# Four lanes through a two-layer decoder: bias sums behind the local divisions on GpSimd, main weights behind the second lane's values, and new order tables

## The chip, the cores and the metric

The kernel runs on one core of a Trainium2 chip. The metric is the device time of one execution in microseconds; runs are given as a median with their lowest and highest. A measurement of this kernel tells a difference of about 0.2%, some 3 us, from none.

## What is computed

The input is 16 sequences of 128 tokens by 256 columns, and a context of the same size. Six blocks follow one another, each added to the stream `x`:

```
x = x + L0_attn(layernorm(x))    # 32 query heads on 8 key heads, width 64, rotary, window of 32 keys, sinks
x = x + L0_xattn(layernorm(x))   # 16 heads of 16 over the context (both parts of it), RMS-normed q and k
x = x + L0_ffn(layernorm(x))     # router over 64, top 8: scaled row plus mixed bias rows
x = x + L1_attn(layernorm(x))    # 32 query heads of 8 on 8 key heads, plus a memory read
x = x + L1_xattn(layernorm(x))   # retention; its scores are summed over the batch before abs and max
x = x + L1_ffn(layernorm(x))     # 8 experts, top 2, silu(gate) * up, then down
```

The sum over the batch in the fifth block means that all 16 sequences have to be through the fourth block before any goes on.

## The kernel before

The program has three parts. The **front** (to about 325 us) computes queries, keys and values of the first block and all that comes from the context, and stores them in memory (`q_kept`, `k_kept`, `v_kept`, `kT_kept`, `vp_kept`, `c_kept`). The **middle** (325 to 1273 us) takes the sequences through the first four blocks. The **end** does the retention block, sorts rows by expert and runs the experts.

The change is in the middle. Four *lanes* (`u` = 0 to 3) each have one set of buffers and one pair of PSUM banks, and each takes four sequences, one after another; a pass of a lane over one sequence is a *turn*. A turn is a chain of small *stages*, nearly all dependent on the one before, on TensorE (PE), VectorE (DVE), ScalarE (ACT) and GpSimd (POOL). Each engine's stages of all lanes are written out by hand in one string per engine (`TENSOR_ORDER`, `VECTOR_ORDER`, `SCALAR_ORDER`, `POOL_ORDER`, and `SYNC_ORDER` for the DMAs that SyncE, SP, issues); an entry `2:tr1` is stage `tr1` of lane 2. An engine takes its string strictly in that order: if a stage has to wait, everything behind it on that engine waits too. `in_order` walks a string and calls the functions. The strings of the second to fourth turn repeat one pattern of 160 PE entries.

Stages that the text speaks of, in the order of a lane's turn:

- `S0a`, `S0b` (PE): local scores; `s00`, `s01` (DVE, L1907 to L1910): maximum and difference; `e00`, `e01` (ACT, L1558): exponents; `l00`, `l01` (DVE, L1917 to L1919): sums and reciprocals; `n00`, `n01` (POOL, `normed0`, L1726): the local division, 128x1024 times the reciprocals.
- `T00`, `T01` (PE, L1245) transpose them; `h00`, `h01` (ACT, L1572), `t00`, `t01` (DVE, L1924) split them in two halves of 16 bits; `W0a`, `W0b` (PE) weight the values; `o00`, `o01` (ACT, L1576, L1577) copy out; `P0` (PE, 32 matmuls with `wo`) projects.
- `x0` (POOL, `bias0`, L1716): adds the row `BO` of biases to `xr`, the lane's copy of `x`. It waits for all of the lane's value and `x` loads. `a6` (DVE, L1929) adds `P0`'s result to `xr` and takes the variance; `rs1` (POOL, L1697, L1698) its inverse root; `n1` (DVE, L1899); `xb` (POOL, L1720) the next bias; `tr1`, `q1` (PE); `qf` (DVE, L1947); `rq` (ACT, L1587); `pq` (POOL, again L1697, L1698); `a7q` (DVE, L1951, L1937, L1938).
- `pk1`, `S1a`, `S1b`, `R1`, `U1a`, `U1b`, `pv1` (PE): the second block's attention, with `qT1`, `qR1` (ACT, L1591), `x1a`, `g1a`, `g1b`, `x1b` (ACT, L1566, L1568), the maxima `m10`, `m11` (DVE, L1957, L1964) and the low halves `y1a`, `y1b` (DVE, L1970). `a19` (DVE, L2017 to L2023) and `R3` belong to the fourth block, whose stages are built alike.

On SP, `q` of a lane is 12 DMAs, `v` is five, `x` and `kT` one each. `kT` waits for the lane's `W0b` (it loads into the values' buffer). `v` has two riders: `weights()`, seven DMAs with all matrices of the middle, `wo` (2 MB) among them, and `clear()`, which writes 19.5 MB of blank rows to `scratch` for the experts in ten DMAs. `clear()` goes behind lane 3's first values.

Of the kernel before, what the change touches and what calls it, by code (L numbers as in the profile page):

```python
# [75 lines left out]
0:S4a 2:tr2 3:U1b 2:rl 0:S4b 1:pk3 0:R3 1:mem 0:U3a 1:S3a 2:rwT 1:S3b 0:U3b 2:eb 3:pv1 1:S4a 0:pv3 1:S4b 0:U4a 2:tr3 1:R3
3:atr 0:U4b 2:qkv3 1:U3a 0:pv4 3:prj 1:U3b 2:pk3 0:tr4 2:mem 0:mx1 3:tr2 1:pv3 0:mx2 3:rl 2:S3a 1:U4a 0:S0a 2:S3b 3:rwT
1:U4b 3:eb 0:S0b 2:S4a 2:S4b 3:tr3 3:qkv3 2:R3 1:pv4 2:U3a 2:U3b 3:pk3 1:tr4 1:mx1 3:mem 1:mx2 2:pv3 3:S3a 0:T00 1:S0a 3:S3b
2:U4a 0:T01 3:S4a 2:U4b 1:S0b 3:S4b 3:R3 2:pv4 3:U3a 0:W0a 3:U3b 0:W0b 2:tr4 2:mx1 0:P0 2:mx2 3:pv3 1:T00 3:U4a 2:S0a 0:tr1
1:T01 3:U4b 0:q1 2:S0b 1:W0a 1:W0b 3:pv4 1:P0 3:tr4 0:pk1 3:mx1 2:T00 3:mx2 0:S1a 3:S0a 2:T01 0:S1b 1:tr1 1:q1 3:S0b 0:R1  # L80
2:W0a 0:U1a 2:W0b 1:pk1 0:U1b 2:P0 0:pv1 1:S1a 3:T00 0:atr 1:S1b 2:tr1 0:prj 3:T01 1:R1 2:q1 1:U1a 3:W0a 0:tr2 1:U1b 0:rl
3:W0b 2:pk1 0:rwT 3:P0 0:eb 1:pv1 2:S1a 3:tr1 1:atr 3:q1 1:prj 0:tr3 2:S1b 0:qkv3 3:pk1 2:R1 3:S1a 2:U1a 0:pk3 1:tr2 3:S1b
2:U1b 0:mem 1:rl 3:R1 0:S3a 3:U1a 2:pv1 0:S3b 1:rwT 3:U1b 1:eb 0:S4a 2:atr 2:prj 0:S4b 1:tr3 1:qkv3 0:R3 2:tr2 3:pv1 0:U3a
2:rl 1:pk3 0:U3b 3:atr 1:mem 2:rwT 1:S3a 2:eb 0:pv3 1:S3b 3:prj 0:U4a 1:S4a 2:tr3 0:U4b 2:qkv3 1:S4b 3:tr2 3:rl 1:R3 0:pv4
1:U3a 2:pk3 1:U3b 2:mem 0:tr4 2:S3a 0:mx1 1:pv3 0:mx2 2:S3b 1:U4a 3:rwT 0:S0a 3:eb 2:S4a 1:U4b 0:S0b 2:S4b 3:tr3 3:qkv3 2:R3
1:pv4 2:U3a 2:U3b 3:pk3 1:tr4 1:mx1 3:mem 1:mx2 2:pv3 3:S3a 0:T00 1:S0a 3:S3b 2:U4a 0:T01 3:S4a 2:U4b 1:S0b 3:S4b 3:R3 2:pv4
3:U3a 0:W0a 3:U3b 0:W0b 2:tr4 2:mx1 0:P0 2:mx2 3:pv3 1:T00 3:U4a 2:S0a 0:tr1 1:T01 3:U4b 0:q1 2:S0b 1:W0a 1:W0b 3:pv4 1:P0
3:tr4 0:pk1 3:mx1 2:T00 3:mx2 0:S1a 3:S0a 2:T01 0:S1b 1:tr1 1:q1 3:S0b 0:R1 2:W0a 0:U1a 2:W0b 1:pk1 0:U1b 2:P0 0:pv1 1:S1a
3:T00 0:atr 1:S1b 2:tr1 0:prj 3:T01 1:R1 2:q1 1:U1a 3:W0a 0:tr2 1:U1b 0:rl 3:W0b 2:pk1 0:rwT 3:P0 0:eb 1:pv1 2:S1a 3:tr1
1:atr 3:q1 1:prj 0:tr3 2:S1b 0:qkv3 3:pk1 2:R1 3:S1a 2:U1a 0:pk3 1:tr2 3:S1b 2:U1b 0:mem 1:rl 3:R1 0:S3a 3:U1a 2:pv1 0:S3b  # L90
# [2072 lines left out]
```

How the kernel before makes its waits and increments, by code:

```python
            def wait(self):  # L369
                self.eng.wait_ge(self.sem, self.n)
# [79 lines left out]
        def front_waits(eng):  # L450
            eng.wait_ge(sig("front_done"), 1)
# [2 lines left out]
            def ranked(it):  # L454
                pe.wait_ge(sig("b_chosen"), it + 1)
                pe.matmul(ps_b(0, 1, 5 * NE, 256), tri[:, 0:P], chosen[:].rearrange("p b e -> p (b e)"),
                          start=True, stop=False, skip_group_check=True)
                for i in range(4):
                    m = pe.matmul(ps_b(0, 1, (4 - i) * NE, 256 + (i + 1) * NE).rearrange("p (b e) -> p b e", e=NE),
                                  tri[:, P:2 * P], chosen[:, i:i + 1, :].to_broadcast([P, 4 - i, NE]),
                                  start=False, stop=False, skip_group_check=True)
                m.then_inc(sig("b_ranks"), 1)
# [1 line left out]
            def W(name, n):  # L464
                pe.wait_ge(sig(name, n % 4), at(name, n // 4, n % 4))
# [7 lines left out]
            def mixed(n):  # L473
                u = n % 4
                pe.wait_ge(sig("b_normed", u), 16 * (n // 4 + 1))
                pe.wait_ge(sig("v_back"), 16)
                if n >= 4:
                    pe.wait_ge(sig("b_logits", u), n // 4)
                pe.wait_ge(sig("mix_ready"), 1)
                for h in range(2):
                    mm(ps_b(u, 0, P, h * P), mixT[:, h, :], vall[:, n, h, :], True, True)
                for k in range(KT_):
# [33 lines left out]
            def turned_rows(j):  # L516
                pe.wait_ge(sig(f"row_in{j % 6}"), 16 * (j // 6 + 1))
                if j >= 1:
```

## Time and profile before

| | |
|---|---|
| median of 3 runs | 1625.15 us (1622.35 to 1625.71) |
| profiled execution, its own time | 1620.06 us |
| its span, first to last instruction | 1618.3 us |
| busy in the span: PE, DVE, ACT, POOL | 73%, 66%, 38%, 29% |
| mean granted TensorE clock | 0.791 |
| the middle | 325 to 1273 us |

The shares are means over three parts with different limits. Where an idle stretch has a price is told by the chain of work that ended last, and by what an engine waited for.

### The profile page before, as it was taken

How to read it: one execution, taken by the hardware profiler on the slowest of the kernel's cores; microseconds unless marked ns; L12 is line 12 of the kernel's file. 1: busy time of each engine (PE TensorE's matmuls, PEld its weight loads, DVE VectorE, ACT ScalarE, POOL GpSimd, SP SyncE). 2: the span in 40 equal slices, each digit the busy share in tenths (PEclk: the TensorE clock that was granted, in tenths of full speed). 3: DMA queues.
4: the chain of work that ended last, by engine and by line, in shares of the span. 5: the costliest groups of instructions: out<-in, count | busy, mean ns of one | idle time of the engine just before them, and what ended most of it. 6: DMA issues, size and time to landing. Idle time of an engine off the chain costs nothing.

```text
span 1618.3 us, 28591 instructions
## 1 busy us (share of the span) xinstructions
...
## 2 busy tenths in 40 slices
...
DMA packets 133699, 160.42 MB, mean 99 GB/s; under 512 B 10880, under 2 KB 112320, under 8 KB 132096
## 3 DMA queue, kind: packets, MB, share of 16 engines
...
q14 instruction: 40, 0.33, 0.1%
...
## 4 chain that ended last, share of the span: by engine, by line
PE 38%; DVE 30%; SPq 7%; issue 6%; ACT 6%; POOL 5%; DMA 5%; POOLq 0%; DVEq 0%; ACTq 0%
PE ps L1083 32%; DVE st L1957 4%; SPq L944 3%; SPq L1075 3%; DVE ptf L1970 3%; DMA out<-ptf 2%; POOL ptf L1666 1%; DVE st L1907 1%; DVE big L1910 1%; ACT big L1566 1%; DVE ptf L1924 1%; POOL ptf L1667 1%; PE ps L1294 1%; POOL qst L1672 1%; DVE experts L764 1%
## 5 line engine op out<-in xcount | busy, mean ns | idle before, releaser
L1697 POOL TENSOR_TENSOR rstd<-mv,eps 128x1 f32<-128x1 f32 x64 | 18.7, 292 | 491.8 <-DVE mv L1895 491.4
L1970 DVE TENSOR_TENSOR ptf<-big,ptf 128x1024 f16<-128x1024 f32 x96 | 118.0, 1230 | 21.1 <-ACT ptf L1568 13.9
L1566 ACT ACTIVATE big<-ps 128x1024 f32<-128x1024 f32 x96 | 98.4, 1026 | 81.9 <-PE ps L1083 65.7
L1957 DVE TENSOR_REDUCE st<-ps 128x8 f32<-128x1024 f32 x96 | 116.5, 1213 | 6.9 <-PE ps L1083 6.7
L1769 DVE TENSOR_TENSOR big<-ps,xT 128x1024 f32<-128x1024 f32 x80 | 93.7, 1217 | 31.3 <-PE ps L1083 25.9
L1568 ACT ACTIVATE ptf<-ps 128x1024 f16<-128x1024 f32 x96 | 98.5, 1026 | 27.2 <-PE ps L1083 27.2
L1083 PE MATMUL ps<-experts,ptf 128*128 x312 | 100.7, 384 | 0.0
L883 POOL DMA_INDIRECT out<-ptf x39 | 60.7, 1557 | 135.7 <-ACT ptf L639 108.0
L1666 POOL TENSOR_TENSOR ptf<-big 128x512 f32<-128x512 f32 x40 | 63.2, 1580 | 124.8 <-DVE big L1769 124.8
L1591 ACT ACTIVATE big<-ps 128x1024 f16<-128x1024 f16 x64 | 65.3, 1024 | 79.4 <-PE ps L1294 73.4
L1572 ACT ACTIVATE ptf<-ps 128x1024 f16<-128x1024 f32 x32 | 32.8, 1024 | 156.0 <-PE ps L1245 156.0
L1245 PE MATMUL ps<-ident,big 128*128 128x128 f32 x256 | 39.6, 305 | 67.3 <-POOL big L1726 62.1
L1726 POOL TENSOR_TENSOR big<-big,st 128x1024 f32<-128x1024 f32 x32 | 68.5, 2142 | 62.0 <-DVE st L1919 62.0
L831 DVE TENSOR_TENSOR vall<-vall,ps 128x512 f32<-128x512 f32 x39 | 26.8, 688 | 89.4 <-ACT vall L627 89.4
L1473 ACT ACTIVATE qst<-ptf 128x1024 f16<-128x1024 f32 x32 | 33.8, 1057 | 130.0 <-POOL ptf L1667 130.0
L1924 DVE TENSOR_TENSOR ptf<-ps,ptf 128x1024 f16<-128x1024 f32 x32 | 38.8, 1214 | 64.4 <-ACT ptf L1572 64.0
L1086 PE MATMUL ps<-mask,identm 128*128 128x256 bf16 x128 | 24.7, 327 | 76.6 <-DMA k_low<-k_kept 65.3
L1083 PE MATMUL ps<-big,vhl 32*128 32x128 f16 (+1 forms) x768 | 59.9, 266 | 27.0 <-ACT ptf L1568 19.7
L1083 PEld LDWEIGHTS ps<-vp,ptf 128*128 128x128 f16 x2304 | 65.9, 101 | 20.7 <-DVE ptf L1970 17.9
L1083 PE MATMUL ps<-vp,ptf 128*128 128x9 f16 (+1 forms) x2304 | 68.2, 170 | 10.9 <-DVE ptf L1970 10.3
L1294 PE MATMUL ps<-identb,vhl 128*128 128x128 f16 x544 | 56.8, 270 | 25.8 <-DVE vhl L1964 18.7
L1083 PE MATMUL ps<-vhl,big 32*128 32x128 f16 (+1 forms) x768 | 59.2, 267 | 21.1 <-DVE vhl L1964 17.3
...
## 6 DMA issues: line engine op xcount, KB each, us to landing
...
```

Source lines behind the costliest of these rows:

```text
L883: pool.indirect_dma_start(out_rows, bass.IndirectOffsetOnAxis(ap=place, axis=0), row_out[j % 3], None, compute_op=ALU.add).then_inc(sig("l ...
L1083: return pe.matmul(o, l, r, start=start, stop=stop)
L1294: m = pe.transpose(psb(u, b)[:, j * P:(j + 1) * P], packed[u][:, j * P:(j + 1) * P], identb[:])
L1566: S(u, f(big[u][:, 0:1024], ps_all[u], ACT.Exp, scale=scale), f"x{n}{h}")
L1568: S(u, f(pt_h[u][:, 1024 * h:1024 * h + 1024], ps_all[u], ACT.Exp, scale=scale), f"g{n}{h}")
L1591: S(u, f(dst[u], psb(u, 0), ACT.Copy), name)
L1666: pool.tensor_tensor(o[:, :, 0, :], t[:, 0, 0], t[:, 1, 1], ALU.subtract)
L1726: S(u, pool.tensor_tensor(b16, b16, l_[:, :, None].to_broadcast([P, 16, 64]), ALU.mult), f"n0{h}")
L1769: m = tt(t[:, i].rearrange("p a s t -> p (a s) t"), p, table[:, None, :].to_broadcast([P, 8, T]), ALU.mult)
L1924: S(u, tt(pt_l[u][:, c], ps_all[u], pt_h[u][:, c], ALU.subtract), f"pt0l{h}")
L1957: link(red(m_, ps_all[u].rearrange("p (a t) -> p a t", a=8), AX.X, ALU.max))
L1970: S(u, tt(pt_l[u][:, c], big[u][:, 0:1024], pt_h[u][:, c], ALU.subtract), f"y{n}{h}")
```

## The change

The dependencies and the instructions stay; what changes is the order in which engines take them, and the order in which DMAs are asked for. On POOL a lane's bias sum `x0` goes from ahead of its divisions `n00`, `n01` to behind them. On SP the main weights go behind lane 1's values instead of lane 0's. All five strings are new, for the first turn, for the repeated pattern and for the last turn. The first lines of each string:

```diff
-    "pool": ["xr0", "n00", "n01", "rstd1", "xrb", "q1rstd", "rstd2", "rstd3", "rstd4"],
+    "pool": ["n00", "n01", "xr0", "rstd1", "xrb", "q1rstd", "rstd2", "rstd3", "rstd4"],
...
 TENSOR_ORDER = """
-0:S0a 1:S0a 2:S0a 0:S0b 3:S0a 1:S0b 0:T00 0:T01 1:T00 0:W0a 2:S0b 0:W0b 1:T01 3:S0b 0:P0 1:W0a 2:T00 1:W0b 0:tr1 3:T00 0:q1
-1:P0 0:pk1 2:T01 0:S1a 3:T01 1:tr1 0:S1b 1:q1 2:W0a 0:R1 3:W0a 2:W0b 0:U1a 1:pk1 2:P0 0:U1b 1:S1a 3:W0b 1:S1b 2:tr1 3:P0
+0:S0a 0:S0b 1:S0a 0:T00 1:S0b 0:T01 0:W0a 2:S0a 0:W0b 1:T00 2:S0b 1:T01 2:T00 0:P0 1:W0a 2:T01 3:S0a 0:tr1 1:W0b 0:q1 2:W0a
+1:P0 0:pk1 3:S0b 0:S1a 2:W0b 2:P0 0:S1b 1:tr1 3:T00 1:q1 0:R1 2:tr1 3:T01 0:U1a 2:q1 1:pk1 3:W0a 0:U1b 1:S1a 3:W0b 1:S1b
+2:pk1 3:P0 0:pv1 1:R1 2:S1a 0:atr 3:tr1 1:U1a 0:prj 2:S1b 1:U1b 3:q1 0:tr2 0:rl 2:R1 1:pv1 2:U1a 0:rwT 1:atr 0:eb 1:prj
...
 SCALAR_ORDER = """
+2:o01 3:e01 1:xT1 3:h00 1:rq 0:qR1 2:xT1 3:h01 0:x1a 0:g1a 1:qT1 2:rq 3:o00 0:g1b 0:x1b 3:o01 2:qT1 1:qR1 0:aT1 3:xT1 1:x1a
...
 POOL_ORDER = """
-0:x0 1:x0 2:x0 3:x0 0:n00 0:n01 1:n00 1:n01 2:n00 2:n01 0:rs1 3:n00 0:xb 3:n01 0:pq 1:rs1 1:xb 1:pq 2:rs1 2:xb 3:rs1 3:xb
+0:n00 0:n01 0:x0 1:n00 1:n01 2:n00 2:n01 1:x0 0:rs1 0:xb 2:x0 0:pq 1:rs1 1:xb 3:n00 3:n01 3:x0 2:rs1 2:xb 1:pq 2:pq 3:rs1
...
 VECTOR_ORDER = """
+0:s00 0:s01 0:l00 0:l01 1:s00 0:t00 1:s01 0:t01 1:l00 1:l01 2:s00 1:t00 2:s01 1:t01 2:l00 2:l01 2:t00 0:a6 0:n1 2:t01 3:s00
+0:qf 0:a7q 1:a6 3:s01 0:m10 1:n1 3:l00 3:l01 2:a6 0:m11 2:n1 1:qf 3:t00 1:a7q 3:t01 2:qf 0:y1a 1:m10 2:a7q 0:y1b 1:m11 3:a6
...
 SYNC_ORDER = """
-0:q 0:v 0:x 1:q 1:v 1:x 2:q 2:v 2:x 3:q 3:v 3:x 0:kT 0:q 1:kT 1:q 2:kT 2:q 3:kT 3:q 0:v 0:cT 0:sx 0:sn 0:x 1:v 1:cT 1:sx
+0:q 1:q 0:v 0:x 2:q 1:v 1:x 3:q 0:kT 2:v 2:x 3:v 1:kT 3:x 0:q 1:q 2:kT 2:q 3:kT 3:q 0:v 0:cT 0:sx 0:sn 0:x 1:v 1:cT 1:sx
...
-                if seq(u) == 0:
+                if seq(u) == 1:
                     weights()
```

POOL at the start of the middle, before (`xr` of lane n is `xrn`, `big0<-big0` is lane 0's divisions):

```order
L1716 TENSOR_TENSOR xr0<-xr0,rows 128x256
L1716 TENSOR_TENSOR xr1<-xr1,rows 128x256
L1716 TENSOR_TENSOR xr2<-xr2,rows 128x256
L1716 TENSOR_TENSOR xr3<-xr3,rows 128x256
L1726 TENSOR_TENSOR big0<-big0,st320 128x1024 x2
L1726 TENSOR_TENSOR big1<-big1,st321 128x1024 x2
L1726 TENSOR_TENSOR big2<-big2,st322 128x1024 x2
```

The same place now, to lane 2's inverse root:

```order
L1726 TENSOR_TENSOR big0<-big0,st320 128x1024 x2
L1716 TENSOR_TENSOR xr0<-xr0,rows 128x256
L1726 TENSOR_TENSOR big1<-big1,st321 128x1024 x2
L1726 TENSOR_TENSOR big2<-big2,st322 128x1024 x2
L1716 TENSOR_TENSOR xr1<-xr1,rows 128x256
...
L1726 TENSOR_TENSOR big3<-big3,st323 128x1024 x2
L1716 TENSOR_TENSOR xr3<-xr3,rows 128x256
L1697 TENSOR_TENSOR rstd2<-mv2,eps 128x1
L1698 TENSOR_TENSOR rstd2<-rstd2,eps 128x1
```

No division stands behind lane 3's bias sum any more; lane 2's inverse root does.

SP around the clearing, before (`vhl` holds values and later `kT`, `xr` is `x`):

```order
L944 DMA vhl3<-v_kept 64x2x512 x4
L944 DMA vp13<-vp_kept 128x544
L1071 DMA out_0<-blank 128x256
L1075 DMA scratch<-blank 128x15x260 x10
L944 DMA xr3<-in_x 128x256
L944 DMA vhl0<-kT_kept 128x1024
```

And now:

```order
L944 DMA vhl0<-kT_kept 128x1024
L944 DMA vhl2<-v_kept 64x2x512 x4
L944 DMA vp12<-vp_kept 128x544
L944 DMA xr2<-in_x 128x256
L944 DMA vhl3<-v_kept 64x2x512 x4
L944 DMA vp13<-vp_kept 128x544
L1071 DMA out_0<-blank 128x256
L1075 DMA scratch<-blank 128x15x260 x10
L944 DMA vhl1<-kT_kept 128x1024
L944 DMA xr3<-in_x 128x256
```

Lane 0's `kT`, which waits for its `W0b`, now stands ahead of the clearing and of lane 2's and 3's values; lane 1's `kT` and lane 3's `x` stand behind the clearing.

DVE in the repeated pattern ahead of lane 2's second maximum (`st322<-ps2`), before:

```order
L1986 TENSOR_TENSOR xr1<-ps1,xr1 128x256
L1893 BN_STATS bst1<-xr1 128x6
L1895 BN_AGGR mv1<-bst1 128x2
L1951 SCALAR_TENSOR_TENSOR big3<-big3,rstd3,rows 128x256
...
L2017 TENSOR_SCALAR big0<-ps0 128x256
...
L2023 TENSOR_TENSOR vp30<-ps0,vp30 128x8x8
L1957 TENSOR_REDUCE st322<-ps2 128x8
L1964 TENSOR_SCALAR vhl2<-st322 128x8
```

And now:

```order
L1986 TENSOR_TENSOR xr1<-ps1,xr1 128x256
L1893 BN_STATS bst1<-xr1 128x6
L1895 BN_AGGR mv1<-bst1 128x2
L1957 TENSOR_REDUCE st322<-ps2 128x8
L1964 TENSOR_SCALAR vhl2<-st322 128x8
L1899 TENSOR_SCALAR xn1<-xr1,mv1,rstd1 128x256
L2017 TENSOR_SCALAR big0<-ps0 128x256
```

Lane 3's `a7q` (L1951 and two behind it) and lane 0's `a19` (seven rows from L2017 to L2023) are behind that maximum now, not ahead of it.

## Rows read from the trace of the kernel before

**Rows 1.** The page's first line
```profile
span 1618.3 us, 28591 instructions
```
**Rows 2.** Windows A:B: busy us of each engine (instructions), granted clock, DMA share, GB/s
```profile
386.00:441.00 55.00, 0.00 (x0) 0.00 (x0) 0.32 (x1) 0.00 (x0) 0.33 (x1) 0.50 1.05 324
846.00:1053.00 207.00, 172.24 (x2151) 135.22 (x2148) 167.37 (x346) 101.16 (x156) 43.47 (x72) 0.76 0.27 62
```
**Rows 3.** Chain of work that ended last, end of the clearing: start, us, what
```profile
422.22 5.84 SPq L1075
428.10 12.50 DMA xr<-in_x
```
**Rows 4.** POOL in order of time: start, us, line, operation [idle before <- releaser]
```profile
347.49 0.72 POOL L1716 TENSOR_TENSOR xr<-xr,rows 128x256 f32<-128x256 f32 x1 [35.01 <-DMA xr<-in_x]
440.67 0.72 POOL L1716 TENSOR_TENSOR xr<-xr,rows 128x256 f32<-128x256 f32 x1 [69.38 <-DMA xr<-in_x]
441.35 3.76 POOL L1726 TENSOR_TENSOR big<-big,st 128x1024 f32<-128x1024 f32 x2
471.65 0.56 POOL L1698 TENSOR_TENSOR rstd<-rstd,eps 128x1 f32<-128x1 f32 x1
```
**Rows 5.** SP's DMA issues in order of time
```profile
324.73 1.75 SPq L944 DMA_DIRECT2D xall<-q_kept  x4
374.04 54.02 SPq L1075 DMA_DIRECT2D scratch<-blank  x10
458.20 0.34 SPq L944 DMA_DIRECT2D vhl<-kT_kept  x1
```
**Rows 6.** DVE in order of time: n1, a7q's first, a maximum
```profile
472.81 0.32 DVE L1899 TENSOR_SCALAR xn<-xr,mv,rstd 128x256 f32<-128x256 f32 x1
478.86 0.48 DVE L1951 SCALAR_TENSOR_TENSOR big<-big,rstd,rows 128x256 f32<-128x256 f32 x1 [0.36 <-POOL rstd L1698]
486.32 1.22 DVE L1957 TENSOR_REDUCE st<-ps 128x8 f32<-128x1024 f32 x1
```
**Rows 7.** ACT in order of time: rq, a copy of 128x1024
```profile
477.40 0.42 ACT L1587 ACTIVATE big<-big 128x256 f32<-128x256 f32 x1 [0.30 <-DVE big L1947]
485.21 1.02 ACT L1572 ACTIVATE ptf<-ps 128x1024 f16<-128x1024 f32 x1
```
**Rows 8.** PE in order of time, first turn: T00, lane 3's P0, lane 0's pv1
```profile
443.30 1.97 PE L1245 MATMUL ps<-ident,big 128*128 128x128 f32 x8 [59.80 <-POOL big L1726]
506.06 7.17 PE L1083 MATMUL ps<-wo,vall 128*128 128x256 f32 x32
513.07 1.08 PE L1083 MATMUL ps<-vp,ptf 128*128 128x17 f16 x37
```
**Rows 9.** PE: lane 0's P0 in the third and fourth turn
```profile
856.68 9.01 PE L1083 MATMUL ps<-wo,xall 128*128 128x256 f32 x32
1063.11 7.17 PE L1083 MATMUL ps<-wo,xall 128*128 128x256 f32 x32 [0.27 <-ACT xall L1577]
```
**Rows 10.** Chain, third turn: lane 3's bias sum, lane 1's pk1
```profile
901.07 0.72 POOL xr L1716
904.07 0.62 PE ps L1294 x8
```
**Rows 11.** DVE in order of time: lane 3's a7q to lane 2's m11
```profile
943.73 0.45 DVE L1951 SCALAR_TENSOR_TENSOR big<-big,rstd,rows 128x256 f32<-128x256 f32 x1
947.25 1.21 DVE L1957 TENSOR_REDUCE st<-ps 128x8 f32<-128x1024 f32 x1
```
**Rows 12.** PE's two longest waits in that turn: 2:R1, 2:U3b
```profile
948.75 0.34 PE L1294 MATMUL ps<-identb,vhl 128*128 128x128 f16 x3 [2.97 <-DVE vhl L1964]
1030.68 0.51 PE L1083 MATMUL ps<-big,vhl 32*128 32x128 f16 x6 [2.79 <-ACT ptf L1568]
```
**Rows 13.** One line's instructions: ns least/median/most, first and last start
```profile
L1716 POOL TENSOR_TENSOR xr<-xr,rows x16: 722/724/953, 347.5 to 1097.1; 128x256 f32<-128x256 f32 x16
L1726 POOL TENSOR_TENSOR big<-big,st x32: 1899/1902/2754, 441.3 to 1115.3; 128x1024 f32<-128x1024 f32 x32
```

More of the change, by code:

```diff
@@ L76 @@
[L76 to L90, printed above, removed]
```

159 lines of the change are left out of this document (85 added, 74 removed).

## The prediction

> **What bounds the kernel now.** The profiled execution took 1620.06 us around a span of 1618.3 [rows 1]; the median of the runs, 1625.15, lies 5.1 us (0.3%) above it. A difference under 0.2% can't be told from none.
>
> First I read the busy time by stretch. From 386 to 441 us TensorE, ScalarE and VectorE do next to nothing, while the DMA engines are full at 324 GB/s [rows 2]. This is the start of the middle: the four lanes have their scores and stand still. Then the chain of work that ended last: it goes through SP's ten issues of the clearing, the last at 422.22, then through the landing of one `x` load, 12.5 us after its issue at 428.10 [rows 3]. The view of GpSimd in order of time says who waits for it: the fourth bias sum, lane 3's, runs at 440.67 after 69.38 us of waiting, and 0.7 us later the first divisions run, though lane 0's own bias sum was done at 347.49 [rows 4]. All four sums stand ahead of all divisions, and lane 3's `x` is asked for behind the clearing, whose issues take 54.02 us from 374.04 on [rows 5]. So lane 0's divisions wait for lane 3's load, and TensorE's first transpose for them, 59.80 us [rows 8].
>
> After that the lanes run in a fixed pattern. Lane 0's `P0` starts at 856.68 and 1063.11 [rows 9]: a turn takes 206.4 us, in which TensorE is busy for 172 and VectorE for 167 [rows 2]. Neither is full; each lane is one chain of dependent stages, and a turn ends when its waits in the engines' queues are through. What one place is worth is read there.
>
> **The start, part by part.** The change keeps every instruction, so nothing is added to or taken from any engine; all of it is waits.
>
> *When the clearing runs.* SP now has 67 DMAs ahead of lane 0's `kT` (four times 12, two times 5, 2 of `x`, 7 of weights). Four issues take 1.75 us [rows 5], so at some 0.47 us each they are out by 324.7 + 31.5 = 356. Then `kT` waits for lane 0's `W0b`. In the kernel before, first division to `kT`'s issue is 441.35 to 458.20 [rows 4, 5], 16.9 us. Its first division can now start when its sums are done; its queries are the first loads in both kernels, and I take about 349 (estimate: near the 347.49 at which its own bias sum ran). So `kT` goes out at about 366. Behind it stand 12 short DMAs, 7 us, then the clearing: from about 373, as before (374.04). What follows the clearing is again lane 3's `x`, now with lane 1's `kT` (256 KB, 0.8 us at 324 GB/s) ahead: it lands at 440.67 + 0.8 = 441.5. I keep 3 us both ways for this.
>
> *What runs meanwhile.* With the sums behind the divisions, lanes 0, 1 and 2 go on. In the new strings the first place that needs lane 3's `x` is GpSimd's `3:x0`, and behind it stands `2:rs1`. It holds back `2:n1` on VectorE, hence `2:tr1` on TensorE, and `1:qf` behind `2:n1`, which ScalarE's `1:rq` waits for. Everything ahead of these (three `P0`, lane 0 to `R1`, lane 1 to `q1`) has 60 us to run in. The weights, now asked for later, are needed by lane 0's `P0` at about 366 and are in the queue before that; cover for a lateness is the idle time to 441, about 30 us, since three `P0` are 22 us of it [rows 8]. So both changes of load order are costed at nothing.
>
> *What is left after 441.5.* To lane 3's `P0`, the first long piece that waits: `3:x0` 0.7 and `2:rs1` 0.8 (0.56 and the addition ahead of it) [rows 4]; `2:n1` 0.4 and `1:qf` 0.4 [rows 6, 7]; `1:rq` 0.4; on ScalarE `0:qR1`, `2:xT1`, `3:h01`, `0:x1a`, `0:g1a`, `1:qT1`, five at 1.0 and a small one, 5.3 [rows 7]; `1:S1a` 0.6; `1:m10` 1.4 and `2:a7q` 1.4 (0.48 and two like it) [rows 6]; `2:pk1` 0.6. That is 12.0, and with a tenth of a microsecond for each of ten handovers 13.0. `3:P0` starts at 454.5; before, 506.06 [rows 8]. `0:pv1` follows after 7.2 us at 461.7; before, 513.07. Both say 51 us earlier. Upper end: the whole idle stretch of 55 us [rows 2]. Lower end: right after the stall a transpose group took 1.97 us [rows 8], half clock speed; if the pieces after it also run so, some 5 more, and with the 3 above 43. I take 51: the two places agree.
>
> **The repeated pattern.** Three turns follow in it or its tail. I look at where TensorE waits and which entries the new strings put there.
>
> - `2:R1` waits 2.97 us [rows 12] for `2:m11`, which stands behind lane 3's `a7q` and lane 0's `a19` on VectorE, 943.73 to 947.25 [rows 11]. Both are now behind it: 3 us off.
> - Lane 1's `pq` waits behind `3:x0`, a bias sum whose load came at 901.07; `1:pk1` follows at 904.07 [rows 10]. Now `pq` is ahead. TensorE has other work there, so I take 0.5.
> - `2:U3b` waits 2.79 us for ScalarE [rows 12]. Lane 3's `pk3` now stands between `U3a` and `U3b`, and lane 0's `e01` behind ScalarE's two copies: 1 to 2 off.
>
> Against this, lane 3's `tr1`, `q1` and `pv1` come later (`pv1` from ahead of `0:U3a` to behind `0:U4b`), and its next stages have to make that up; the strings give no price for it. Sum of the gains 5; I take 4 a turn, nearer to them since VectorE's waits are the ones removed and lane 3 stood waiting elsewhere. Ends: 0 and 8 a turn. Three turns: 12 us.
>
> *Bias sums beside VectorE's work.* A sum takes 0.72 us, at most 0.95; a division 1.90 and at most 2.75 [rows 13]. In the pattern the sums were amid VectorE's work before too, so I take 0; if each of four a turn took 0.85 more on the path, 3.4 a turn would go. The Trainium skill (SBUF — State Buffer, Who interferes with whom) says that a VectorE instruction with two SBUF inputs and a GpSimd one that reads SBUF exclude each other, the later one waiting out the whole of the earlier. By that rule moving sums off an idle stretch costs; with the row's 0.85 the time would be 10 us above my sum, 1572. The stretched divisions agree with it.
>
> **Sum.** 51 + 12 = 63. Against the profiled execution 1620.06 - 63 = 1557; against the median 1625.15 - 63 = 1562.
>
> **Rivals.**
>
> - *The pattern gives nothing.* The removed waits come back as lane 3's, or as stretched sums. For it: each lane is a full chain, and lane 3 loses places. Time 1625 - 51 = 1574, up to 1590 if 5 us a turn are lost.
> - *The pattern gives 8 or more a turn.* For it: 34 us a turn are idle on TensorE. Against it: the lanes' chains. 1625 - 51 - 24 = 1550 and down to 1536.
> - *The clearing comes late.* SP now stands at lane 0's `kT` until `W0b` ends; each us by which that is later than 366 delays the clearing, lane 3's `x` and all. If lane 0 took 20 us more, the gain at the start is 31: 1582 to 1600. Against it: nothing else is ahead of lane 0 in any string.
> - *Slower.* Lane 3's delayed `pv1` becomes the longest chain: if its stages from there to its next `S0a` can't be shortened, each turn is longer by the places it lost. It decides from 51 / 3 = 17 us a turn; the move is past about 16 entries of TensorE, and each turn longer by 18 gives 1625 - 51 + 54 = 1628.
> - *It doesn't do what it says.* If another wait behind the clearing held lane 0 too, all would stand as now: 1625. Lane 0's and 1's values and `x` are all ahead of the clearing, which speaks against it.
>
> **Chances.** Forecast (1548 to 1574) 0.55; pattern gives nothing (1574 to 1590) 0.22; gives more (1536 to 1548) 0.11; clearing late (1582 to 1600) 0.07; no change 0.02; slower 0.03. Predicted 1562. The range 1540 to 1592 leaves out no change, slower, half of the late clearing and part of the best case, 0.15 in all. Faster by over 0.2%: 0.95; within it 0.02; slower 0.03.
>
> **What would show it.** Lane 0's first division at about 349 and `kT` issued near 366; the clearing's issues from about 373 and `3:x0` at 441 to 442; lane 3's `P0` at 454 to 456 and lane 0's `pv1` at 462; between them and 386 us some TensorE work, but still an idle stretch before 441. In the pattern lane 0's `P0` every 202 to 203 us and no wait over 0.5 at `2:R1`. The middle ends at 1210 instead of 1273. Wrong would make it: `3:x0` later than 446, or turns over 206.

## The result, and the profile after

The changed kernel takes 1558.09 us, the median of 4 runs (1552.99 to 1560.88), beside 1625.43 for the kernel before in the same comparison. The ratio is 0.9567, 95% interval 0.9509 to 0.9625. The forecast was 1562 in a range of 1540 to 1592. The profiled execution took 1552.99 us, 67.1 less than that of before. Both profiled executions lie at the lower end of their kernel's times, and the parts read below are those of this one pair.

The page's first lines of the changed kernel; the second is busy us (share of the span) and instructions:

```profile
span 1551.2 us, 28591 instructions
PE 1158.1 (75%) x11110; PEld 802.3 (52%) x11110; DVE 1064.4 (69%) x2082; ACT 614.1 (40%) x964; POOL 476.9 (31%) x572
```

Not an instruction more or less, and a span 67.1 us shorter [rows 1]. Next, windows of the changed kernel, columns as in [rows 2]: the stretch of the old standstill, one turn from lane 0's `pv1` to the next, and the tail from the fourth `pv1` to the end of the middle:

```profile
386.00:447.40 61.40, 32.24 (x406) 27.60 (x404) 18.91 (x36) 10.59 (x19) 10.39 (x17) 0.79 1.09 320
853.70:1055.10 201.40, 163.85 (x2151) 129.93 (x2150) 166.42 (x344) 100.84 (x156) 44.25 (x73) 0.80 0.19 47
1055.10:1205.50 150.40, 110.90 (x1361) 81.64 (x1359) 112.88 (x259) 71.98 (x109) 18.14 (x49) 0.68 0.05 16
```

The DMA engines are as full as before (320 GB/s), but TensorE now works for 32 of those 61 us. GpSimd of the changed kernel in order of time, answering to [rows 4]:

```profile
349.32 1.90 POOL L1726 TENSOR_TENSOR big<-big,st 128x1024 f32<-128x1024 f32 x1 [35.91 <-DVE st L1919]
353.48 0.72 POOL L1716 TENSOR_TENSOR xr<-xr,rows 128x256 f32<-128x256 f32 x1
445.38 0.72 POOL L1716 TENSOR_TENSOR xr<-xr,rows 128x256 f32<-128x256 f32 x1 [29.05 <-DMA xr<-in_x]
```

Lane 0's first division runs 92 us earlier. Lane 3's bias sum still waits, 29.05 us, for its `x`. SP of the changed kernel says why, answering to [rows 5]:

```profile
368.06 0.34 SPq L944 DMA_DIRECT2D vhl<-kT_kept  x1
376.43 53.88 SPq L1075 DMA_DIRECT2D scratch<-blank  x10
430.35 5.75 SPq L944 DMA_DIRECT2D vhl<-kT_kept  x1
436.15 0.79 SPq L944 DMA_DIRECT2D xr<-in_x  x1
```

The chain of work that ended last in the changed kernel goes over the same place as in [rows 3], through the landing of `x` and lane 3's bias sum:

```profile
436.15 9.17 DMA xr<-in_x
445.38 0.72 POOL xr L1716
```

And TensorE in order of time, answering to [rows 8] (lane 2's `tr1`, lane 3's `P0`, lane 0's `pv1`):

```profile
447.38 0.69 PE L1282 MATMUL ps<-ident,xn 128*128 128x128 f32 x2 [27.97 <-DVE xn L1899]
459.08 7.13 PE L1083 MATMUL ps<-wo,vall 128*128 128x256 f32 x32
466.04 1.36 PE L1083 MATMUL ps<-vp,ptf 128*128 128x17 f16 x48
```

A standstill of 59.80 us has become one of 27.97. Lane 0's `pv1` comes 47.0 us earlier. TensorE in the pattern, answering to [rows 9, 12]: lane 0's `P0` in the third turn, then `2:R1` and `3:pk3` in the turn after the 853.70 above:

```profile
798.10 8.37 PE L1083 MATMUL ps<-wo,xall 128*128 128x256 f32 x32
884.47 0.62 PE L1294 MATMUL ps<-identb,vhl 128*128 128x128 f16 x8 [0.39 <-DVE vhl L1964]
966.81 1.25 PE L1294 MATMUL ps<-identb,vhl 128*128 128x128 f16 x10 [4.01 <-DVE ptf L2028]
999.48 8.37 PE L1083 MATMUL ps<-wo,xall 128*128 128x256 f32 x32
```

Between these two `P0` lie 201.4 us (206.4 before; from `pv1` to `pv1` the two full turns before took 205.3 and 204.1). The wait at `2:R1` is 0.39 instead of 2.97; the one at `2:U3b` is gone, and 4.01 us stand right ahead of it, at `3:pk3`.

### The profile page after: what moved, and what is told of

It reads as the page before. It is cut to its first block, busy times and chain, and to the rows that moved or that the text cites. A ratio compares the mean times of both kernels' runs of the same rounds, so it can differ in the third digit from the quotient of the medians.

```text
span 1551.2 us, 28591 instructions
## 1 busy us (share of the span) xinstructions
PE 1158.1 (75%) x11110; PEld 802.3 (52%) x11110; DVE 1064.4 (69%) x2082; ACT 614.1 (40%) x964; POOL 476.9 (31%) x572
## 4 chain that ended last, share of the span: by engine, by line
DVE 32%; PE 31%; DMA 12%; issue 7%; POOL 5%; SPq 5%; ACT 4%; POOLq 0%; DVEq 0%; ACTq 0%
PE ps L1083 23%; DMA out<-ptf 9%; DVE st L1957 4%; SPq L1075 3%; DVE ptf L1970 3%; PE ps L1086 2%; PE ps L1294 2%; DVE st L1907 2%; DVE big L1910 2%; SPq L944 1%; POOL ptf L1666 1%; DVE bst L1893 1%; PE ps L1245 1%; POOL ptf L1667 1%; ACT big L1566 1%
## 5 line engine op out<-in xcount | busy, mean ns | idle before, releaser
L1294 PE MATMUL ps<-identb,vhl 128*128 128x128 f16 x544 | 51.7, 254 | 46.0 <-DVE vhl L1964 15.0
L1083 PE MATMUL ps<-vp,ptf 128*128 128x9 f16 (+1 forms) x2304 | 67.6, 171 | 12.3 <-DVE ptf L1970 12.1
L1294 PEld LDWEIGHTS ps<-identb,vhl 128*128 128x128 f16 x544 | 40.0, 114 | 59.4 <-DVE vhl L1964 20.8
L1282 PE MATMUL ps<-ident,xn 128*128 128x128 f32 x128 | 34.2, 367 | 42.2 <-DVE xn L1899 41.9
L1083 PEld LDWEIGHTS ps<-vhl,big 32*128 32x128 f16 (+1 forms) x768 | 36.0, 112 | 51.6 <-DVE vhl L1964 38.2
```

The source lines that it names most:

```text
L1083: return pe.matmul(o, l, r, start=start, stop=stop)
L1294: m = pe.transpose(psb(u, b)[:, j * P:(j + 1) * P], packed[u][:, j * P:(j + 1) * P], identb[:])
```

## The experiments

Each kernel's landmarks are read from its own trace, in TensorE's and GpSimd's order of time, in us. "Intervals" are those between lane 0's four `pv1`; "tail" is from the fourth to the last matmul of the middle. The ratio is to the kernel before, run on the same chip. That kernel took 1625.4 us beside the changed one, 1633.2 beside 1, 2, 6 and 7, 1628.3 beside 4, 5, 9 and 10, and 1629.1 beside 3, 8, 11 and 12. So kernels of different chips are compared by their ratios, and a few us between their medians say nothing.

| kernel | median | ratio [95%] | first division | first `0:pv1` | intervals | tail | middle ends |
|---|---|---|---|---|---|---|---|
| before | 1625.4 | 1 | 441.4 | 513.1 | 193.8, 205.3, 204.1 | 157.0 | 1273.3 |
| changed | 1558.1 | 0.957 [0.951, 0.963] | 349.3 | 466.0 | 186.2, 201.5, 201.4 | 150.4 | 1205.5 |
| 1 before, sums behind | 1591.3 | 0.971 [0.964, 0.977] | 376.9 | 477.8 | 200.3, 204.8, 204.8 | 157.0 | 1244.7 |
| 2 before, clearing later | 1570.1 | 0.961 [0.956, 0.967] | 383.2 | 455.5 | 198.1, 208.0, 204.1 | 157.0 | 1222.7 |
| 3 before, both | 1566.7 | 0.962 [0.958, 0.966] | 376.9 | 456.4 | 195.1, 206.6, 202.5 | 155.4 | 1216.0 |
| 4 changed, sums ahead | 1617.3 | 0.994 [0.991, 0.997] | 442.0 | 527.7 | 188.4, 201.6, 201.1 | 150.1 | 1268.9 |
| 5 changed, weights first | 1555.9 | 0.956 [0.951, 0.961] | 348.4 | 468.3 | 187.1, 201.4, 201.4 | 150.4 | 1208.6 |
| 6 changed, clearing behind `x` | 1566.6 | 0.959 [0.954, 0.963] | 348.3 | 436.7 | 229.1, 201.4, 201.4 | 150.4 | 1219.0 |
| 7 changed, clearing behind queries | 1523.4 | 0.933 [0.928, 0.937] | 347.6 | 434.9 | 188.1, 201.4, 201.4 | 150.4 | 1176.2 |
| 8 changed, `x` ahead of `kT` | 1554.8 | one run | 347.9 | 466.5 | 188.0, 201.4, 201.4 | 150.4 | 1207.7 |
| 9 changed, `2:m11` late again | 1567.9 | 0.963 [0.958, 0.968] | 348.0 | 467.4 | 187.4, 205.7, 203.5 | 156.4 | 1220.4 |
| 10 before, `2:m11` early | 1627.2 | 0.998 [0.996, 1.001] | 442.4 | 514.1 | 198.1, 206.7, 204.2 | 155.3 | 1278.4 |
| 11 changed, `3:pk3` back | 1557.4 | 0.955 [0.951, 0.959] | 347.0 | 466.5 | 190.8, 200.8, 201.4 | 150.5 | 1210.0 |
| 12 as 7, `3:a19e` early | 1532.7 | 0.942 [0.938, 0.947] | 348.7 | 436.1 | 187.9, 201.5, 201.4 | 150.5 | 1177.4 |

### The start: what held the lanes

**1, the sums alone.** GpSimd's string of before, with each bias sum behind its lane's divisions in every turn (which also puts lane 1's `pq` ahead of `3:x0`):

```diff
-0:x0 1:x0 2:x0 3:x0 0:n00 0:n01 1:n00 1:n01 2:n00 2:n01 0:rs1
+0:n00 0:n01 0:x0 1:n00 1:n01 1:x0 2:n00 2:n01 2:x0 0:rs1
```

> The kernel before with one part of the change: on GpSimd every lane's bias sum goes behind its divisions (and in the pattern lane 1's pq ahead of lane 3's bias sum); all other strings and SP's order as before. Theory (the stall at the start is the order on GpSimd together with the place of the clearing): the divisions run at about 350, but lane 0's kT is now the thing that stands behind the clearing, behind lane 3's x; it is issued at about 429 and lands at about 442, and lane 0's S1a is the first to wait. S1a was at 485.4, so the start gains 40 to 43; turns stay at 206, since the pattern's strings on TensorE and VectorE are the old ones. Time 1625 - 42 = 1583. Rival (the sums on GpSimd are the whole stall): 0:pv1 near 466 as in the changed kernel, 1578. Second rival (the shorter turns come from the sums' place too): 1583 - 20 = 1563.

The wait for `kT` is there, but the first division came at 376.9, not 350. TensorE of this kernel, in order of time (`1:S0a`, `2:S0a`, then `0:S1a`), and after it GpSimd's first division:

```profile
356.56 1.03 PE L1086 MATMUL ps<-mask,identm 128*128 128x256 bf16 x4 [17.14 <-DMA k_low<-k_kept]
368.07 1.04 PE L1086 MATMUL ps<-mask,identm 128*128 128x256 bf16 x4 [8.77 <-DMA k_low<-k_kept]
447.16 1.01 PE L1083 MATMUL ps<-vhl,big 64*128 64x128 f16 x8 [16.44 <-DMA vhl<-kT_kept]
```

```profile
376.92 1.90 POOL L1726 TENSOR_TENSOR big<-big,st 128x1024 f32<-128x1024 f32 x1 [63.17 <-DVE st L1919]
```

The old TensorE string has `1:S0a` and `2:S0a` ahead of `0:S0b`, so lane 0 waited for the queries of lanes 1 and 2. In the kernel before, that lay hidden under the long stall; with the stall gone it costs 28 us of lane 0's lead. The start gains 35.3 us instead of 42. The trace is of an execution of 1594.8 us (the four took 1575.0 to 1594.8): the middle ends 28.6 earlier in it, while the medians on the same chip differ by 41.9. The turns are those of before: the second rival is out.

**2, the clearing alone.** The kernel before, one call moved:

```diff
 # in load_q, at the end of a lane's queries
+                if seq(u) == 2 * LANES - 1:
+                    clear()
 # in load_v
-                if seq(u) == LANES - 1:
-                    clear()
```

> The kernel before with one edit: the ten DMAs of the clearing are asked for behind lane 3's second queries instead of behind its first values. Nothing else moves. Theory (what held the four lanes was SP's 54 us of issues ahead of lane 3's x, and not the order of the sums by itself): lane 3's x is issued at about 374 and lands at about 376, the divisions start there instead of at 441.35, and the start gains 60 to 65; the turns stay at 206; time 1560 to 1565, so one moved call gives as much as the whole change. Rival (the clearing only moves its cost): its 19.5 MB at 324 GB/s, 60 us, now fall on the lanes' second loads and hold the second turn's values and x, so the gain is 30 or less, 1595 or more.

SP of this kernel (lane 3's `x`, the clearing), and GpSimd (lane 3's sum, the first divisions):

```profile
373.76 1.05 SPq L944 DMA_DIRECT2D xr<-in_x  x1
463.24 51.79 SPq L1075 DMA_DIRECT2D scratch<-blank  x10
```

```profile
382.50 0.72 POOL L1716 TENSOR_TENSOR xr<-xr,rows 128x256 f32<-128x256 f32 x1 [10.45 <-DMA xr<-in_x]
383.19 3.76 POOL L1726 TENSOR_TENSOR big<-big,st 128x1024 f32<-128x1024 f32 x2
```

The load landed 8.7 us after its issue, not 2, so the start gains 57.6. The time, 1570, is 5 above the upper end of the theory, but the kernel before took 1633.2 on this chip: the gain is 63.1, within the 60 to 65 of the theory. In the trace 50.6 us are left at the end of the middle: the intervals are 198.1 and 208.0 instead of 193.8 and 205.3. Experiment 10, with the clearing in its old place and the old start, has 198.1 and 206.7, so such intervals come without the clearing's traffic too; what makes them longer is open. One moved call gives 3.9% where the whole change gives 4.3%, and the two intervals overlap.

**3, both.** Edits 1 and 2 together on the kernel before.

> The kernel before with both edits that free the start: the bias sums behind the divisions on GpSimd, and the clearing behind lane 3's second queries; all else, SP's string and those of TensorE, VectorE and ScalarE, as before. Theory (both edits take away the same stall, so they do not add): lane 0's first division at 377, as with the sums' edit alone, since the old TensorE string has 2:S0a, which waits for lane 2's queries, ahead of 0:S0b; 0:pv1 at 449 to 455, the middle ends 50 to 57 earlier than before, 1565 to 1570, no better than the clearing's edit alone by more than 6 us. Rival (the edits add): 1540.

Theory held: the middle ends 57.3 earlier, where the two edits alone gave 28.6 and 50.6; by the medians, each on its own chip, it is 62.4 where they gave 41.9 and 63.1. They remove the same stall twice.

**4, the sums ahead again in the changed kernel.** GpSimd's string as below, and on SP lane 0's `kT` behind lane 3's `x`:

```diff
-0:n00 0:n01 0:x0 1:n00 1:n01 2:n00 2:n01 1:x0 0:rs1
+0:x0 1:x0 2:x0 3:x0 0:n00 0:n01 1:n00 1:n01 2:n00 2:n01 0:rs1
 ...
-0:q 1:q 0:v 0:x 2:q 1:v 1:x 3:q 0:kT 2:v 2:x 3:v 1:kT 3:x
+0:q 1:q 0:v 0:x 2:q 1:v 1:x 3:q 2:v 2:x 3:v 3:x 0:kT 1:kT
```

> The changed kernel with the bias sums ahead of the divisions again, as before, in every turn, and on SP lane 0's kT behind lane 3's x again (with the sums ahead it could never be issued earlier); all other strings as in the changed kernel. Theory (the stall at the start is the sums' order, the shorter turns are the strings of TensorE, VectorE and ScalarE): the first division is back at about 441 and 0:pv1 at 510 to 513; turns stay at 201 to 202 us; time 1558 + 47 = 1605. Rival (the sums' place also makes the turns shorter, since a sum ahead of a division delays it): turns at 205 or more, 1615 to 1620.

The turns stayed at 201, so the shorter turn doesn't come from the sums' place. SP's string differs from the old one in its first 14 entries alone, which leaves the strings of TensorE, VectorE and ScalarE and the rest of GpSimd's. But the time is the rival's, 1617: after the divisions the new strings need 86 us to lane 0's `pv1` (442.0 to 527.7), the old ones 72. Without the sums' new place the change would have given 0.6%. One line's instructions of this kernel (ns least/median/most) beside those of the changed kernel:

```profile
L1716 POOL TENSOR_TENSOR xr<-xr,rows x16: 722/728/1442, 347.3 to 1107.9; 128x256 f32<-128x256 f32 x16
```

```profile
L1716 POOL TENSOR_TENSOR xr<-xr,rows x16: 721/723/727, 353.5 to 1054.6; 128x256 f32<-128x256 f32 x16
```

**5, the weights behind lane 0's values again** (`seq(u) == 0` for `seq(u) == 1`).

> The changed kernel with the seven DMAs of the main weights behind lane 0's values again, as before. Theory: nothing that waits in the start waits for the weights or for what they delay, so within 0.2% of 1558, at most 1 us either way at lane 0's first projection. Rival (2 MB ahead of lane 1's values and x delay the lanes): 1:n00 or 1:x0 later by up to 6 us and with them the first turn, 1564.

No difference that can be told: 1555.9, ratio 0.956 beside 0.957.

### The start: what was left

**6, the clearing behind lane 3's `x` in the changed kernel**, the call moved from `load_v` to `load_x`.

> The changed kernel with one edit: the clearing is asked for behind lane 3's x instead of behind its values (so behind lane 1's kT too); ahead of lane 2's kT. Theory (28 us of TensorE's idle time in the changed kernel's start is the wait for lane 3's x alone): 3:x0 no longer waits, and lane 2's S1a becomes the first that waits, for a kT issued at about 430 and landed at about 443. Lanes 0, 1 and 3 have work until then, but TensorE's string has 2:S1a right behind 0:pv1 and 1:R1, so 0:pv1 comes earlier than 466.0 by 20 to 28 and the idle time moves behind it; net gain 5 to 15, 1543 to 1553. Rival (idle time just moves, every order string is stopped at the same 443): 1558, no difference. Second rival (the clearing's traffic delays the loads): slower than 1558.

The median is 8 above the changed kernel's 1558, but so is that of the kernel before on this chip, and the ratios, 0.959 and 0.957, can't be told apart: no gain, and by the times no loss that is shown. The traces say more: the second `0:pv1` comes at 665.8, against 652.2 to 657.3 in the changed kernel and in experiments 5, 8, 9 and 11, and the turns behind it take 201.4 as in the changed kernel. The gain that the theory expected is not there. SP of this kernel (the clearing, lane 2's `kT`), and TensorE at `2:S1a`:

```profile
396.00 52.38 SPq L1075 DMA_DIRECT2D scratch<-blank  x10
468.06 0.43 SPq L944 DMA_DIRECT2D vhl<-kT_kept  x1
```

```profile
478.78 1.01 PE L1083 MATMUL ps<-vhl,big 64*128 64x128 f16 x8 [40.28 <-DMA vhl<-kT_kept]
```

`0:pv1` came early as expected (436.7). But lane 3's `x` stands behind lane 1's `kT`, which waits for lane 1's `W0b`, so the clearing itself began at 396.0 instead of 376.4; and 24 DMAs of queries stand between it and lane 2's `kT`. The wait is not the old one made shorter but 40.28 us in another place.

**7, the clearing behind lane 3's second queries in the changed kernel**, the edit of 2.

> The changed kernel with one edit: the clearing is asked for behind lane 3's second queries, after everything that the first turn loads. Theory (what is left of the stall in the changed kernel is SP's 54 us ahead of lane 3's x and lane 1's kT): the 29.05 us that 3:x0 waited and the 27.97 us of TensorE ahead of 2:tr1 go, 0:pv1 comes at about 438, and all else moves with it: 1558 - 28 = 1530, the best of all. Rival (the clearing's traffic comes back): it then runs beside the second turn's loads of values, which are needed about 120 us later; if they or the stores it shares the queues with are late, the gain shrinks to 10 or so, 1548.

GpSimd (lane 3's bias sum) and SP of this kernel:

```profile
414.46 0.72 POOL L1716 TENSOR_TENSOR xr<-xr,rows 128x256 f32<-128x256 f32 x1
```

```profile
441.63 53.78 SPq L1075 DMA_DIRECT2D scratch<-blank  x10
```

No wait at lane 3's sum, `0:pv1` at 434.9, and the 188.1 us after it, under which the clearing now runs, are as long as in experiments 4, 5 and 8. At 1523.4 us (1521.9 to 1526.5) it beats both kernels; its interval does not touch the changed kernel's.

**8, lane 3's `x` ahead of lane 1's `kT`** in SP's string: `3:v 3:x 1:kT` for `3:v 1:kT 3:x`.

> The changed kernel with SP asking for lane 3's x ahead of lane 1's kT instead of behind it. In the changed kernel the first DMA behind the clearing, lane 1's kT, took 5.75 us to issue, and x 0.79; in the kernel before x was the first and took 5.84. Theory (whichever DMA comes first behind the clearing pays 5.8 us of issue while the queue empties, and one of 256 KB ahead of x delays it little): x is issued at 430.4 for 5.8 us and 3:x0 runs at 442 to 443 instead of 445.38. Rival (kT's own size made it 5.75, or lane 1's chain needs kT sooner than lane 3 needs x): 3:x0 at 440 or before, and a new wait at 1:S1a. One look; the time may differ by 3 us at most.

SP of this kernel, then GpSimd's `3:x0`:

```profile
430.56 5.76 SPq L944 DMA_DIRECT2D xr<-in_x  x1
436.36 0.79 SPq L944 DMA_DIRECT2D vhl<-kT_kept  x1
```

```profile
444.39 0.72 POOL L1716 TENSOR_TENSOR xr<-xr,rows 128x256 f32<-128x256 f32 x1 [29.25 <-DMA xr<-in_x]
```

The issue times swapped places: whichever stands first behind the clearing takes 5.8 us. The sum ran 1.0 us earlier, so the forecast's 0.8 for `kT` ahead of `x` was about right, and the theory's 442 to 443 was not: 13.8 us lie between the issue of `x` and the sum, where the kernel before has 12.6 [rows 3, 4]. Why is open.

### The repeated pattern

**9, `2:m11` back where it was.** VectorE's pattern in the changed kernel:

```diff
-2:m11 1:n2 0:a19 0:a19e
+1:n2 0:a19 2:m11 0:a19e
```

> The changed kernel with one entry of VectorE's repeated pattern moved back to where it was: lane 2's second maximum m11 behind lane 0's a19, three times. Theory (part of the shorter turn is this wait, as forecast 3 us of it): TensorE waits 2 to 3 us at 2:R1 again and each turn grows by as much, three turns, 1558 + 6 to 9 = 1564 to 1567. Rival (the wait at 2:R1 was filled from other lanes' slack and is worth nothing now): within 0.2% of 1558, with the wait at 2:R1 back and the turns at 201.4.

The theory's direction held, at more than its size: 1567.9 is 12 us above experiment 5 on the same chip. The middle ends 11.8 later than there, and 14.9 later than in the changed kernel; 2.6 of these 14.9 lie ahead of the second `0:pv1`, and the moved entries stand behind it. TensorE of this kernel at `2:R1` in the third turn; then in the tail lane 0's `qkv3` and `2:R1`, and the latter two in the changed kernel:

```profile
894.90 0.62 PE L1289 MATMUL ps<-identb,vhl 128*128 128x128 f16 x8 [4.03 <-DVE vhl L1959]
...
1094.69 2.62 PE L1078 MATMUL ps<-wm,xT 128*128 128x384 f32 x4
1101.09 1.03 PE L1289 MATMUL ps<-identb,vhl 128*128 128x128 f16 x8 [3.78 <-DVE vhl L1959]
```

```profile
1083.90 1.56 PE L1083 MATMUL ps<-wm,xT 128*128 128x384 f32 x4
1085.84 0.62 PE L1294 MATMUL ps<-identb,vhl 128*128 128x128 f16 x8 [0.38 <-DVE vhl L1964]
```

(This kernel's line numbers are 5 lower.) In the third turn 3.6 us more of waiting are partly given back at `0:pk3`, which had waited 2.27; 2.1 are left when the turn ends. In the turn before it only 0.5 us of the same wait are left two thirds through the turn, but 4.2 are lost in the end; 1.9 of them are the `P0` of lanes 0 and 1, which take 9.19 and 8.19 us instead of 8.37 and 7.13. In the tail it costs 6.0. Windows of 10 us there, of this kernel and of the changed one; the longer wait at `2:R1` runs from 1097.3 to 1101.1:

```profile
1089.00:1099.00 10.00, 7.22 (x28) 4.20 (x27) 5.95 (x16) 1.49 (x4) 3.15 (x10) 0.66 0.00 0
```

```profile
1080.10:1090.10 10.00, 6.26 (x54) 4.31 (x52) 8.29 (x23) 2.94 (x7) 3.06 (x10) 1.00 0.01 2
```

The granted clock is 0.66 instead of 1.00, and the same matmuls (`qkv3`) take 2.62 us instead of 1.56. But the clock fell ahead of the wait. One pair of transposes in this kernel and in the changed one, each 26.1 us behind the fourth `0:pv1`:

```profile
1090.13 0.69 PE L1277 MATMUL ps<-ident,af 128*128 128x128 f32 x2 [0.62 <-DVE af L1972]
```

```profile
1081.16 0.44 PE L1282 MATMUL ps<-ident,af 128*128 128x128 f32 x2 [0.62 <-DVE af L1977]
```

Over these 26.1 us TensorE did the same in both kernels, with the same waits to 0.01 us and at a clock of 1.00. In the 7.2 us behind them the clock is 0.53 here and 1.00 there. So `2:R1` comes 6.3 us late: 3.4 are its longer wait, 2.9 are slower matmuls ahead of it. What made the clock fall 26.1 us into the tail here, and later there, no run shows.

**10, the same edit alone in the kernel before**, `2:m11` ahead of `3:a7q` and `0:a19`.

> The kernel before with one entry of VectorE's repeated pattern moved: lane 2's second maximum m11 ahead of lane 3's a7q and lane 0's a19. Theory (the 2.97 us wait at 2:R1 is on the path of the turn): turns 203.5 instead of 206.4, 1625 - 9 = 1616. Rival (another lane's chain sets the turn, and the wait is slack that is returned elsewhere): turns 206, 1625, with the wait at 2:R1 gone and another in its place, at the stages that wait for 3:a7q or 0:a19.

The rival's case: 1627.2, ratio 0.998. TensorE of this kernel in the third turn, at `3:pk1` with `2:R1` behind it in one row, and at `3:S1a`, the next entry:

```profile
951.54 1.07 PE L1293 MATMUL ps<-identb,vhl 128*128 128x128 f16 x16 [1.68 <-DVE vhl L1937]
953.54 0.62 PE L1082 MATMUL ps<-vhl,big 64*128 64x128 f16 x8 [0.93 <-ACT big L1590]
```

The 2.97 us at `2:R1` are gone, but the three entries together wait 2.61 us, 3.31 before: `3:pk1`, which the old string has right ahead of `2:R1`, now waits for the late `3:a7q`. The new TensorE string has those stages of lane 3 later. That would make the early `m11` worth something there and not here; it was not tried by itself.

**11, `3:pk3` behind `2:U3b` again in the changed kernel.**

```diff
-2:U3a 3:pk3 2:U3b
+2:U3a 2:U3b 3:pk3
```

> The changed kernel with 3:pk3 behind 2:U3b again in TensorE's repeated pattern, as in the kernel before, three times. The forecast had credited this move with 1 to 2 us a turn; the trace shows 2:U3b's 2.79 us of waiting gone and 4.01 at 3:pk3 in its place. Theory (the move gives nothing or costs): the wait becomes 1 to 2.8 at 2:U3b and the rest at 3:pk3, its sum as before, turns within 0.5 us of 201.4, time within 0.2% of 1558. Rival (the forecast's): turns 1 to 2 us longer, 1561 to 1564.

TensorE of this kernel, at the two entries:

```profile
969.33 0.61 PE L1083 MATMUL ps<-big,vhl 32*128 32x128 f16 x8 [2.05 <-ACT ptf L1568]
971.29 0.93 PE L1294 MATMUL ps<-identb,vhl 128*128 128x128 f16 x7 [1.34 <-DVE ptf L2028]
```

3.39 us of waiting in place of 4.01, and the two full turns and the time as they were: no gain of this move can be told. One thing doesn't fit: the first interval, which holds the first of the three moved entries, is 190.8 us, where the other kernels with the new strings, experiment 6 apart, have 186.2 to 188.4. TensorE is busy for 159.88 us of it instead of 152.61, at a clock of 0.72 instead of 0.76. Whether the move does that, one trace can't say.

**12, that wait shortened at its source**, on top of experiment 7: `3:a19e`, for which `3:pk3` waits, ahead of `0:s01` on VectorE.

```diff
-3:a19 0:s01 3:a19e
+3:a19 3:a19e 0:s01
```

> The changed kernel with the clearing behind lane 3's second queries, and one more edit: in VectorE's repeated pattern 3:a19e goes ahead of 0:s01, three times. 3:pk3, which the new TensorE string put between 2:U3a and 2:U3b, waits 4.01 us each turn for 3:a19e, and 3:a19e stands behind the 2.77 us of 0:s01. Theory (that wait is on the path of the turn): the turn of 201.4 us becomes 198.6 to 200, three times, 1523 - 5 to 8 = 1515 to 1518, the best of all. Rival (0:e01 and with it 0:T01 then come late by the 0.87 us of a19e, or the clock falls elsewhere): turns 201 to 202, 1523.

TensorE of this kernel, `3:pk3` and `3:mem`:

```profile
936.01 0.89 PE L1294 MATMUL ps<-identb,vhl 128*128 128x128 f16 x10 [1.33 <-DVE ptf L2028]
941.00 1.12 PE L1083 MATMUL ps<-mem,ptf 64*128 64x65 f32 x8 [3.13 <-DVE ptf L2033]
```

2.7 us less at `3:pk3`, and 2.5 more two entries on, where `3:mem` waits for `3:a20`, which had not moved. The intervals are those of experiment 7 to 0.2 us. The median, 1532.7 (1525.7 to 1538.4), is worse: the ratio is 0.942 where experiment 7, on another chip, has 0.933, and the 95% intervals just miss each other. Two executions took 1526 and 1528 us and two 1538. The profiled one is that of 1525.7, which is 1 us above that of experiment 7; why the others took longer can't be read from it, beyond their mean granted clock of 0.806 beside 0.820. So the theory's gain of 5 to 8 is not there, and what costs 10 us in two executions is open.

## Why the prediction was right, and where it was not

**The stall's cause.** Right, and by experiment: the four sums ahead of the divisions, and lane 3's `x` behind the clearing. Experiments 1 and 2 each free the start, 3 shows that it is one stall, and 4 brings it back. What the prediction left out is the first entries of TensorE's string. That the sums' place frees lane 0 at 349 needs `0:S0b` ahead of the other lanes' scores; with the old string it is 377.

**The term of the start: 51 forecast, 47.0 measured.** The forecast had `kT` at 366, the clearing from 373 and `3:x0` at 441.5; it was 368.06, 376.43 and 445.38. So 3.9 us were missed ahead of `3:x0`: 2.4 because the clearing began that much later than before (`kT` 2 us late, and the 12 short DMAs took 8.0 instead of 7), the rest in how long after the clearing's last issue `x` landed. From `3:x0` to `0:pv1` the forecast had 20.2 us and 20.7 were measured, over the chain it named (13.7 to lane 3's `P0` for 13.0), though the granted clock was 0.50 from 447 to 450 us. The weights cost nothing, as forecast (experiment 5). Two steps missed at no cost. SP's 67 DMAs ahead of lane 0's `kT` were out at 365.2 and not at 356, and `kT` still had 2.8 us to wait for its `W0b`. Lane 0's `P0`, put at about 366, began at 380.58, as `2:T00` ahead of it waited 6.26 us for GpSimd; the idle stretch behind it took that up.

**The term of the pattern: 12 forecast, 20.8 measured.** The middle ends 67.8 earlier, 47.0 of which are there at the first `pv1`. The intervals give 7.6, 3.8 and 2.7 and the tail 6.6. The forecast of 4 a turn fits the two full turns. What failed is that it counted three turns of 4 "in it or its tail", where there are four stretches, and the first interval and the tail gave 14.2 between them. The whole came out within 5 us of the forecast (67.8 for 63) because the two misses go opposite ways, 4.0 less at the start and 8.8 more here; that is luck. By its parts:

- `2:R1`, 3 us a turn: its direction held and its size was small. The entry moves in the three later turns alone. Undone, it costs 12.3 us there in the trace (4.2, 2.1 and 6.0, experiment 9) and 12.0 in the medians of one chip, where the forecast had 9. That is nearly all of the 13.1 us that the last two intervals and the tail gained. Only 3.6, 3.6 and 3.4 us of it are the wait itself; what is given back and lost behind it, and 2.9 us ahead of it in the tail, go with the granted clock.
- `2:U3b`, 1 to 2: wrong. The wait moved to `3:pk3` and grew to 4.01; put back, the full turns don't change (experiment 11), and shortened at its source, it comes back at `3:mem` (experiment 12).
- `pq` ahead of `3:x0`, 0.5: no run tests it by itself. Experiment 1 makes this move together with the sums' in the old strings, and its turns are 204.8 and 204.8 beside 205.3 and 204.1. Experiment 4 leaves `pq` there too.
- The first interval's 7.6: not in the forecast, and no experiment takes it apart. It stays with the new strings when the start is the old one (188.4 in experiment 4), and which entry of them earns it is open. The old strings give 193.8 to 200.3 there. Experiment 10 moves nothing ahead of the end of this interval and has 198.1 where the kernel before has 193.8, so one and the same order spreads by 4 us there.

**What the sum of waits misses.** Without its clock the pattern can't be read. A turn of the kernel before from `pv1` to `pv1`, to be held against that of the changed kernel above:

```profile
912.20:1116.30 204.10, 169.99 (x2150) 133.46 (x2149) 166.69 (x344) 100.83 (x156) 43.53 (x73) 0.77 0.19 47
```

In the old turn TensorE is busy 169.99 of 204.1 us and idle for 34.1; in the new one it is busy 163.85 of 201.4 and idle for 37.6, with the same matmuls. The turn is shorter although TensorE waits *more*: the granted clock is 0.80 instead of 0.77. The tail of the kernel before:

```profile
1116.30:1273.30 157.00, 115.80 (x1361) 84.48 (x1359) 113.76 (x259) 72.20 (x109) 19.39 (x49) 0.64 0.05 15
```

Of its 6.6 us 4.9 are busy time of TensorE (115.80 to 110.90), and 1.7 are waits. In the first interval it is the other way round: 2.1 are busy time (154.66 to 152.61), and 5.5 are waits. The granted clock goes between its two levels, 1.2 and 2.4 GHz, many times in a turn, and which matmuls run at which is not settled by the order of entries alone (experiment 9, the tail). The Trainium skill (TensorE: Matmul & The Clock Gate, Part 1: The HAM clock gate) says that the clock is half or full according to how busy TensorE has been recently. The trace agrees behind the changed kernel's wait of 27.97 us, where the clock is 0.50 from 447 to 450 us and 1.00 from 453 to 456.

**Sums beside VectorE's work, costed at nothing.** Right, and better than that: the 16 sums take 721 to 727 ns each in the changed kernel, 763 on the mean and up to 953 before [rows 13], and up to 1442 with the sums ahead again (experiment 4). The sum with 1442 and the VectorE instruction that ran beside it:

```profile
831.18 1.44 POOL L1716 TENSOR_TENSOR xr<-xr,rows 128x256 f32<-128x256 f32 x1
```

```profile
830.83 1.22 DVE L1970 TENSOR_TENSOR ptf<-big,ptf 128x1024 f16<-128x1024 f32 x1
```

This agrees with the rule of the Trainium skill (SBUF — State Buffer, Who interferes with whom): `big` and `ptf` are both in SBUF, the VectorE instruction began first, and the sum ended 0.57 us behind it, at twice its normal length. It struck three sums in their old places and none in the new ones, so its 10 us did not come. Of the 32 divisions six still take 2.75 us in the changed kernel, nine before.

**The rivals.** The pattern's 8 a turn was not reached, nor its nothing. The clearing came 2.4 us late, far from the 20 of that rival. Lane 3's `pv1` comes later (75 us behind lane 0's in the turns of the pattern, 60 to 61 before), and yet no turn is longer than before.
